# Keys of two attentions turned by 32x32 block transposes and DMAs in place of TensorE transposes

**Profiler page.** The page is one execution under the profiler, slowest core; times in us unless marked ns, Lnnn a source line. Parts: engine busy times, 40 slices in busy tenths (PEclk is TensorE's granted clock), DMA queues, the critical chain, the costliest instruction groups (busy, mean ns, idle before and its releaser), DMA issues. The chain is left out here.

```text
span 1764.4 us, 27805 instructions
## 1 busy us (share of the span) xinstructions
PE 1577.8 (89%) x9749; PEld 965.2 (55%) x9880; DVE 1102.9 (63%) x2061; ACT 1038.9 (59%) x1874; POOL 1103.4 (63%) x782
## 2 busy tenths in 40 slices
PE   2788999999999999689889999999976899999668
PEld 0366666666666654344555555555533877764323
DVE  7446666666666675582577777777744575657463
ACT  1338877777778775331365666666641486768241
POOL 6527868677686776443577877678643376657261
PEclk9898999999999999899999999999998999999879
DMA  3214555464554546500245543444441166547500
GB/s 119 113 61 104 129 106 141 89 152 127 106 140 90 115 109 130 185 22 13 95 115 134 136 130 79 133 132 96 102 90 60 46 145 143 115 84 148 170 41 24
DMA packets 245611, 188.32 MB, mean 107 GB/s; under 512 B 23729, under 2 KB 237105, under 8 KB 238305
## 3 DMA queue, kind: packets, MB, share of 16 engines
q1 hardware_dynamic: 241104, 148.27, 36.1%
q10 hardware_dynamic: 4368, 38.28, 5.9%
HBM read 76.35 MB, written 1.05 MB: 44 GB/s over the span
## 5 line engine op out<-in xcount | busy, mean ns | idle before, releaser
L926 POOL TENSOR_TENSOR l1x_probs<-l1x_exp,l1x_probs 128x768 bf16<-128x768 f32 x128 | 233.0, 1829 | 89.2 <-ACT l1x_probs L685 89.1
L926 POOL TENSOR_TENSOR l2x_probs<-l2x_exp,l2x_probs 128x512 bf16<-128x512 f32 x128 | 163.6, 1282 | 68.9 <-ACT l2x_probs L685 68.7
L677 ACT ACTIVATE l1x_exp<-psum,l1x_exp_bias,l1x_q_scale 128x768 f32<-128x768 f32 x128 | 126.6, 989 | 112.9 <-DVE l1x_exp_bias L856 112.5
L31 PE MATMUL psum<-round_weights_hi,context_T_hi 128*128 128x256 bf16 (+1 forms) x640 | 173.9, 272 | 9.7 <-PEq L1467 6.1
L677 ACT ACTIVATE l2x_exp<-l2x_exp,l2x_exp_bias 128x512 f32<-128x512 f32 x128 | 92.3, 721 | 150.4 <-DVE l2x_exp_bias L850 149.7
L854 DVE TENSOR_REDUCE l1x_score_max<-psum 128x1 f32<-128x768 f32 x128 | 121.9, 953 | 92.2 <-PE psum L33 92.1
L33 PE MATMUL psum<-round_weights_hi,context_T_lo 128*128 128x256 bf16 (+1 forms) x640 | 173.8, 272 | 0.0
L32 PE MATMUL psum<-round_weights_lo,context_T_hi 128*128 128x256 bf16 (+1 forms) x640 | 173.8, 272 | 0.0
L936 POOL TENSOR_TENSOR round_weights_lo<-round_weights,round_weights_hi 128x1024 bf16<-128x1024 f32 (+1 forms) x60 | 124.3, 2075 | 66.0 <-ACT round_weights_hi L710 65.9
L926 POOL TENSOR_TENSOR l3x_probs<-l3x_exp,l3x_probs 128x768 bf16<-128x768 f32 x64 | 116.4, 1823 | 48.5 <-ACT l3x_probs L685 48.4
L873 DVE STREAM_TRANSPOSE l1x_prob_blocks<-l1x_probs 128x768 f32<-128x768 f32 x128 | 124.2, 970 | 28.6 <-POOL l1x_probs L926 28.4
(11 more groups left out here) (379 smaller groups left out, 4747.9 us busy)
## 6 DMA issues: line engine op xcount, KB each, us to landing
l1x_pT<-l1x_prob_blocks SPq DMA_DIRECT2D x512, 96.0 KB, 2.3
l2x_pT<-l2x_prob_blocks SPq DMA_DIRECT2D x512, 64.0 KB, 2.0
l3x_pT<-l3x_prob_blocks SPq DMA_DIRECT2D x256, 96.0 KB, 2.3
round_weights<-l_qkv_dram ACTq DMA_DIRECT2D x12, 1536.0 KB, 6.0
l1x_wo_raw<-l_wo_dram ACTq DMA_DIRECT2D x7, 1024.0 KB, 8.2
l2x_wo_raw<-l_wo_dram ACTq DMA_DIRECT2D x7, 1024.0 KB, 8.3
round_weights<-l_qkv_dram SPq DMA_DIRECT2D x4, 1536.0 KB, 10.4
l3f_w_raw<-l_w_dram SPq DMA_DIRECT2D x6, 1024.0 KB, 12.8
```

Of the source, the lines that this page charges most:

```text
L31: pe.matmul(out, lh, rh, start=first, stop=False)
L677: act.activation(E[:], E[:] if self.rope else c.ps[:, lo:hi], ACT.Exp, bias=self.bias[:, i:i + 1], scale=scale, accum_out=self.sums[:, i:i ...
L926: pool.tensor_tensor(low, self.E[u % 3][:], high, ALU.subtract).then_inc(self.p_lo, 1)
```

**Starting point.**

| | before |
|---|---|
| time, median of 3 runs | 1770.67 us (1770.29 to 1772.57) |
| profiled execution, its own time | 1766.18 us |
| span of the profile | 1764.4 us |
| busy share of the span: PE, DVE, ACT, POOL | 89%, 63%, 59%, 63% |
| layer 1 attention, stretch 160 to 640 us: PE, DVE, ACT, POOL busy | 467.91, 306.39, 373.86, 356.35 us |
| layer 3 attention, stretch 1350 to 1550 us: PE, DVE, ACT, POOL busy | 188.60, 118.70, 123.44, 111.88 us |
| L500, fp32 transposes of keys on PE: layer 1, layer 3 | 96, 48 |
| L926, POOL subtraction 128x768 of the probabilities, mean | 1829 ns |
| L873, DVE transpose 128x768 of the probabilities, mean | 970 ns |
| L685, ACT 128x768 high part as words, mean | 1072 ns |
| L1021, DMA of probability blocks, 96 KB, median from issue to landing | 2.3 us |

**Computes.**

```python
kv = jnp.concatenate([context, latents], axis=1)        # 768 keys
q = (latents @ Wq).reshape(bsz, q_len, HEADS, HEAD_DIM)  # layer 1: 32 heads of 128, 8 of keys
k = (kv @ Wk).reshape(bsz, kv_len, KV_HEADS, HEAD_DIM)   # layer 3: 16 heads of 96, 4 of keys
q, k = rms_norm(q, q_norm_w), rms_norm(k, k_norm_w)      # layer 1 only
scores = jnp.einsum('bhgqd,bhkd->bhgqk', qg, k) * scale
probs = jax.nn.softmax(scores, axis=-1)
out = jnp.einsum('bhgqk,bhkd->bhgqd', probs, v)
```

**Change tried.** Layers 1 and 3 drop the six fp32 transposes per half and the reads of their results. The key rows are kept as words of high and low bf16. In layer 1 ScalarE makes the high part of the scaled rows (one operation more, slot 8) and GpSimd the low part (slot 9); in layer 3 ScalarE and VectorE make them as they read the projection. VectorE transposes the 32x32 blocks of 128x768 words (slot 10 of layer 1, slot 7 of layer 3), and four DMAs, in the queue of the probability DMAs, put them into `kT`, from which the score matmuls now read every second bf16. The features of the queries are mixed on the host to the order in which the blocks arrive, and the probability DMAs take their blocks in the new order of keys. In layer 1 the sums of the query squares stay on TensorE, as a function of their own.

```diff
-        self.turn_slots = (9, 10, 13) if rope else (9, 13)
-        self.turn_bank = 3 if rope else 5
+        self.turn_slots = (9, 10, 13) if rope else ()
+        self.key_block_slot = 10 if norm else 7
+        self.turn_bank = 3
...
     def pe_scores(self, pe, u):
-        if u % 8 == 0:
-            self.wait(pe, self.turn_lo, self.XN * H + 2)
+        if u % 8 == 0 and not self.rope:
+            self.wait(pe, self.k_turned, 64 * (H + 1))
+            self.wait(pe, self.job_dve, self.NBLK * (H + 1))
...
-            last = three(pe, c.ps[:, lo + at:lo + end], q, [w[0:HD, at:end] for w in self.kT[H % 2]], True, True)
+            last = three(pe, c.ps[:, lo + at:lo + end], q, [w[0:HD, at:end] for w in self.key_columns(H)], True, True)
...
     def act_key_rows(self, act, H):
+        self.wait(act, self.k_rows, H + 1)
+        self.wait(act, self.k_blocks, H)
+        act.activation(self.key_parts(H)[0], self.key_rows.rearrange("p i n -> p (i n)"), ACT.Copy).then_inc(self.k_hi, 1)
+
+    def key_parts(self, H):
+        return self.word_parts(self.key_words[H % len(self.key_words)][:].rearrange("p i n -> p (i n)"))
...
     def dve_block(self, dve, H, j):
+            elif not self.norm:
+                high, low = (w.rearrange("p (i n) -> p i n", i=self.KB)[:, rows, :] for w in self.key_parts(H))
+                last = dve.tensor_tensor(low, made[:, :, 0:HD], high, ALU.subtract)
...
+    def dve_key_blocks(self, dve, H):
+        if self.norm:
+            self.wait(dve, self.k_lo, H + 1)
+        else:
+            self.wait(dve, self.job_dve, self.NBLK * H + self.KVB)
+        self.wait(dve, self.k_turned, 64 * H)
+        dve.transpose(out=self.key_blocks[:].rearrange("p j i b -> p i j b"),
+                      in_=self.key_words[H % len(self.key_words)][:].rearrange("p i (j b) -> p i j b", b=32))\
+           .then_inc(self.k_blocks, 1)
...
+    def pool_key_low(self, pool, H):
+        self.wait(pool, self.k_hi, H + 1)
+        high, low = self.key_parts(H)
+        pool.tensor_tensor(low, self.key_rows.rearrange("p i n -> p (i n)"), high, ALU.subtract).then_inc(self.k_lo, 1)
...
+    def sp_keys(self, sp, H):
+        n = 32 * self.KB
+        self.wait(sp, self.k_blocks, H + 1)
+        self.wait(sp, self.scored, 8 * (H - 1))
+        for i in range(4):
+            src = self.key_blocks[32 * i:32 * i + 32].rearrange("a j k b -> a j (k b)")
+            sp.dma_start(self.kT[H % 2][0:self.HD, i * n:(i + 1) * n], src).then_inc(self.k_turned, 16)
```

More of the change, by code:

```diff
@@ L54, in __init__ @@
         self.chain_done = self.sem("chain_done")
-        self.attention_sems = {}
+        self.attention_sems, self.piece_loads = {}, []
         self.ps = ctx.enter_context(nc.psum_tensor("psum", [P, 8 * BANK], F32))
@@ L372, in __init__ @@
             "k_sq": H * norm, "k_sum": H * norm, "k_steps": 2 * H * norm, "k_rows": (norm + 2 * rope) * H,
-            "q_steps": 2 * H * norm, "q_rows": 2 * H * rope, "q_scaled": H * norm, "q_summed": H * norm,
+            "q_steps": 2 * H * norm, "q_rows": 2 * H * rope, "q_scaled": H * norm, "q_summed": H * norm, "q_sums_made": H * norm,
+            "k_hi": H * norm, "k_lo": H * norm, "k_blocks": H * (not rope), "k_turned": 64 * H * (not rope),
             "turn_made": self.XN * H, "turn_hi": self.XN * H, "turn_lo": self.XN * H,
@@ L393, in __init__ @@
         self.turn_made, self.turn_hi, self.turn_lo = s["turn_made"], s["turn_hi"], s["turn_lo"]
+        self.q_sums_made, self.k_hi, self.k_lo = s["q_sums_made"], s["k_hi"], s["k_lo"]
+        self.k_blocks, self.k_turned = s["k_blocks"], s["k_turned"]
         self.scored, self.max_done, self.bias_done, self.exp_done = (
@@ L434, in pieces_at @@
         return [p for p in range(first, first + self.job_pieces[r]) if p < 4 * self.NBLK * self.H]
-    def turns_by(self, s):
-        return sum(1 for off in self.turn_slots for h in range(self.H) if 8 * h - self.LEAD + off <= s)
     def word_parts(self, v):
@@ L479, in pe_piece @@
             last.then_inc(self.job_made, 1)
[L481 to L490, removed]
-            self.wait(pe, self.q_rows, 2 * H + k)
[L492 to L506, removed]
-        last.then_inc(self.turn_made, 1)
@@ new lines, in pe_turn @@
+    def pe_turn(self, pe, H, k):
+        c = self.c
+        self.wait(pe, self.turn_lo, 3 * H + k)
+        if k == 0:
+            self.wait(pe, self.k_rows, 2 * H + 2)
+            rows = self.key_rows[H % 2][:].rearrange("p i n -> p (i n)")
+        else:
+            self.wait(pe, self.q_rows, 2 * H + k)
+            rows = self.query_rows[k - 1][:]
+        for i in range(4):
+            last = pe.transpose(c.bank(3, P, at=i * P), rows[:, i * P:(i + 1) * P], c.ident[:])
+        last.then_inc(self.turn_made, 1)
@@ new lines, in pe_query_sums, with key_columns @@
+    def pe_query_sums(self, pe, H, s):
+        c = self.c
+        self.wait(pe, self.q_steps, 2 * H + 2)
+        self.wait(pe, self.x_done, (s - self.PV - 4) // 4)
+        for i in range(2 * GROUP):
+            for part in range(2):
+                last = pe.matmul(c.bank(5, 1, at=i), self.q_sq_parts[part][:, i * P:(i + 1) * P],
+                                 c.ones16[:, 0:1], start=part == 0, stop=part == 1)
+        last.then_inc(self.q_sums_made, 1)
+    def key_columns(self, H):
+        return self.kT[H % 2] if self.rope else self.word_parts(self.kT[H % 2][:])
@@ L511, in pe_scores @@
         H, t, h = self.unit(u)
-        if u % 8 == 0:
-            self.wait(pe, self.turn_lo, self.XN * H + 2)
-        elif u % 4 == 0:
-            self.wait(pe, self.turn_lo, self.XN * (H + 1))
+        if u % 8 == 0 and not self.rope:
+            self.wait(pe, self.k_turned, 64 * (H + 1))
+            self.wait(pe, self.job_dve, self.NBLK * (H + 1))
+        elif u % 4 == 0 and self.rope:
+            self.wait(pe, self.turn_lo, 3 * H + t + 2)
         self.wait(pe, self.max_done if self.rope else self.exp_done, u - self.SLOTS + 1)
@@ L553, in pe_output @@
             self.wait(pe, self.x_done, q)
-            if not self.rope:
-                self.wait(pe, self.turn_lo, self.turns_by(s))
             if self.norm:
@@ L582, in tensor @@
                 self.pe_value_pieces(pe, s)
+            if self.norm:
+                for H in self.half_at(s, 13):
+                    self.pe_query_sums(pe, H, s)
             for k, at in enumerate(self.turn_slots):
                 for H in self.half_at(s, at):
-                    self.pe_turn(pe, H, k, s)
+                    self.pe_turn(pe, H, k)
             for p in self.pieces_at(s):
@@ L619, in act_block @@
                 if j == 0:
-                    self.wait(act, self.turn_made, self.XN * (H - 1))
-                raw = self.key_rows[H % 2]
+                    self.wait(act, self.k_blocks, H - 1)
+                raw = self.key_parts(H)[0].rearrange("p (i n) -> p i n", i=self.KB)
             act.activation(raw[:, rows, :], made[:, :, 0:HD], ACT.Copy).then_inc(self.job_act, 1)
@@ L624, in act_block @@
                 self.wait(act, self.job_act, n + 1)
-                self.wait(act, self.turn_made, self.XN * H)
-                act.activation(self.key_rows[0][:], self.k_raw[:], ACT.Square).then_inc(self.k_sq, 1)
+                self.wait(act, self.k_turned, 64 * H)
+                act.activation(self.key_rows, self.k_raw[:], ACT.Square).then_inc(self.k_sq, 1)
             return
@@ L639, in act_block @@
             if t == 0:
-                self.wait(act, self.turn_made, self.XN * H)
+                self.wait(act, self.q_sums_made, H)
             act.activation(self.q_sq_parts[0][:, cols], made, ACT.Square).then_inc(self.job_act, 1)
@@ L648, in act_key_rows @@
         for i in range(self.KB):
-            last = act.activation(self.key_rows[0][:, i, :], self.k_raw[:, i, :], ACT.Copy, scale=self.k_scale[:, i:i + 1])
+            last = act.activation(self.key_rows[:, i, :], self.k_raw[:, i, :], ACT.Copy, scale=self.k_scale[:, i:i + 1])
         last.then_inc(self.k_rows, 1)
+        self.wait(act, self.k_rows, H + 1)
[3 more added lines that the diff above has]
+        return self.word_parts(self.key_words[H % len(self.key_words)][:].rearrange("p i n -> p (i n)"))
     def turn_target(self, H, k):
         HD, bank = self.HD, self.turn_bank
-        if self.rope and k:
+        if k:
             return (self.c.bank(bank).rearrange("p (h n) -> p h n", h=GROUP),
@@ L821, in dve_key_sums, with dve_query_sums @@
         self.wait(dve, self.k_steps, 2 * H - 1)
-        dve.reduce_sum(self.k_sums[:], self.key_rows[0][:], AX.X).then_inc(self.k_sum, 1)
+        dve.reduce_sum(self.k_sums[:], self.key_rows, AX.X).then_inc(self.k_sum, 1)
+    def dve_key_blocks(self, dve, H):
+        if self.norm:
+            self.wait(dve, self.k_lo, H + 1)
+        else:
+            self.wait(dve, self.job_dve, self.NBLK * H + self.KVB)
[3 more added lines that the diff above has]
+           .then_inc(self.k_blocks, 1)
     def dve_turn(self, dve, H, k):
```

(69 more changed lines are left out.)

**After the run.** The edit cost 0.57% of the run time.

The changed kernel takes 1781.64 us (median of 5 runs, 1778.57 to 1784.40) where the kernel before takes 1770.67 us. The ratio is 1.0057, with a 95% interval of 1.0041 to 1.0073: slower by 10 to 11 us.

A forecast was written before the change was run, and what follows sets the result against it. TensorE was taken to bound the first attention, and the third much alike. Over 24 halves, 24 us saved less 9 us surcharge gave 15; it took 14 and forecast 1757 us, range 1750 to 1766.

The forecast's parts named there:

- What else is added lies beside TensorE: Per half: additions on ScalarE, VectorE and GpSimd (GpSimd 1.83 us) cost no time; VectorE idles 3.00 us in slot 10.
- In each prologue the chain is longer, but projections of the next half cover it: At each prologue: the longer chain is hidden behind projections of the next half; no cost was put on it.
- Removing the transposes: TensorE in both attentions: four transposes with their wait 0.77 us, two later ones about 0.23; 1.0 per half, 24 in all.
- the surcharge: Score matmuls reading every second bf16: 10 ns more per 512 columns, 5 per 256; 0.37 us per half, 9 in all.
- Five steps until the scores need them: The four key DMAs of 2.3 us have five steps before the score matmuls need their data.
- The other side: ScalarE and GpSimd burst, slots 8 and 9, delays maximum and scores 1.5 us per layer 1 half: 1781 us; slower, chance 0.08.

The follow-up runs named there:

- the four kernels with words: Changed kernel (1781.64 us), and it with two weight splits two steps later (1761.93), low words on VectorE (1769.37), or both parts on VectorE (1772.44).

**Why the prediction was wrong.**

The forecast was 1757 us, faster by 14; the kernel came out at 1781.64, slower by 10 to 11. For short, "words" below is the kernel whose keys go as words through block transposes and DMAs, and "turns" the one whose keys TensorE transposes.

**The main cause** is that the two operations that the words add in layer 1, 1.07 us on ScalarE and 1.83 us on GpSimd per half, fall into the steps in which every second half also splits weights on the same two engines (about 1.04 us each on ScalarE and 2.13 us each on GpSimd). Each engine takes its work in the order of its list, so reads of the projections' PSUM banks come late, and TensorE waits: for one of these reads, `v_lo`, 15.0 us in the steady part of layer 1, where it waited 2.1 before. With only two of those weight splits moved two steps away, the changed kernel took 1761.93 us, 0.9955 of the kernel before; with the same move the kernel before gained 0.28%. TensorE's waits for `v_lo` fell to 4.0 us with it.

**The step that failed** is "What else is added lies beside TensorE", with the reading that VectorE idles 3.00 us just where it would wait for GpSimd. That was read in a single half, the one from 376 to 412 us, which has no weight splits next to its key words. In the next half, and in each second one, that idle time is 0.91 us, and right behind it VectorE waits 3.02 us for GpSimd, in the kernel before, to which no word had yet been added. Halves without splits went from 36.48 to 35.82 us, as forecast, and halves with splits from 36.99 to 38.61. The first half of the layer, which has splits of projection weights too, went from 27.88 to 35.31 us, with one wait of TensorE of 4.29 us for VectorE's read of a projection; with the two splits moved it took 30.12. The half after it made up 3.08 us of that loss.

**"In each prologue the chain is longer, but projections of the next half cover it" failed too, by less.** In the first half of layer 1, ScalarE waited 4.79 us for the key DMAs, since the squares of the next keys go into the buffer that these DMAs read:

```profile
129.98 0.84 ACT L632 ACTIVATE l1x_key_blocks<-l1x_k_raw 128x768 f32<-128x768 f32 x1 [4.79 <-DMA l1x_kT<-l1x_key_blocks]
```

With the splits moved in both, this half still took 30.12 us with words (the wait was 2.84 us) and 28.65 with turns. How much of it is the shared buffer is not shown: no run gave the squares a buffer of their own.

**Removing the transposes was sized right for layer 1, and so was the surcharge.** Forecast were 1.0 us off and 0.37 us on per half, a net gain of 0.63; 36.48 less 35.82 is 0.66. By steps: the one with four transposes falls from 4.43 to 3.68 us, the one with two from 4.27 to 4.08, and the other six grow by 0.04 to 0.06 each. The score matmuls of the kernel after now start as far apart as the value products do:

```profile
513.59 0.39 PE L31 MATMUL psum<-l1x_kT,l1x_qT_hi 128*128 128x512 bf16 x1
...
514.27 0.27 PE L31 MATMUL psum<-l1x_kT,l1x_qT_hi 128*128 128x256 bf16 x1
...
514.61 0.38 PE L31 MATMUL psum<-l1x_wo_hi,l1x_oT_hi 128*128 128x512 bf16 x1
```

Three of 512 columns take 0.68 us, 0.227 each, and three of 256 take 0.34, 0.113 each; packed keys gave 0.217 and 0.109.

**Layer 3 was oversized.** The 1.0 us per half held 0.31 us of waiting for scaled key rows, which only layer 1 has. Without it the sum is 0.69 less 0.37, or 0.32; the steady halves went from 33.84 to 33.53 us.

**"Five steps until the scores need them" was right for the key DMAs and beside the point.** Score matmuls waited for them 0.7 us, once. ScalarE, however, waited for them 10.4 us in six waits, for the buffer: besides the 4.79 us, 3.01 just ahead of the one half without splits that took 36.53 us and not 35.82. And they stand in the queue of the probability DMAs. In layer 3, VectorE's waits for those (2.0 us before) came to 4.4 us after, and with the splits moved 5.3 with words against 0.8 with turns; the layer took 2 to 3 us longer from first to last unit in spite of its faster halves. That the key DMAs cause these waits is read from the traces, and no run took them out of the queue.

**The other side was named, and at 1781 us, but with a chance of 0.08** and another path. It had the burst in the steps that make the key words hold the maximum and the scores of every half. In fact the burst holds the reads of projections, and only where splits join it. That its 1781 us came within 1 us of the measured time is luck. That the halves alternate could have been seen: the weights' low parts have 60 operations of 2075 ns in the list of groups before, and the splits' steps stand in the program.

**What the words are worth without the collision** is little: with the two splits moved in both, words took 1761.93 us and turns 1764.29, 0.13% apart. Nor do their traces place this gain in the two attentions: from its first to its last unit layer 1 is 1.4 us shorter with words, where 16 halves at 0.63 us would have been 10, and layer 3 is 3.0 us longer. Layer 1's first scores start 3.0 us earlier with words, but those starts lie between 127.9 and 130.2 us in the four kernels with words, so part of that may be chance. The Trainium skill's page "VectorE: DVE Perf Modes" (Rules for kernel authors) says to use TensorE for a 128x128 transpose where PSUM will do as its target; the two times, 0.13% apart, neither bear that out nor speak against it.

What stays open: with the two splits moved, halves with splits still take 0.78 us more than those without, and the last half but one of layer 1 takes 2.35 us more than with turns. The unmoved split of the output weights fits the first, but no run moved it.

**What to carry to other kernels.**

In a software pipeline, "the engine is idle there" must be read over the whole period of the schedule, not over one turn of it: work that comes every second turn (weight splits, loads) decides whether an added operation fits. Where engines work in order, the cost of an added operation is what comes late behind it, here a read that frees a PSUM bank, so look for what follows it in the queue when that queue is fullest. And a transfer of work off the busiest engine may need its new place in the schedule to be worth anything: the same words lost 10 us or won 8 against the kernel before, by where two other operations stood.

**What the runs showed of the hardware.**

VectorE and GpSimd held each other up where both subtract one tile in SBUF from another. In a variant in which VectorE makes both parts of the key words, its subtraction of 128x768 waited behind a GpSimd operation that had started earlier. The timeline of that kernel:

```profile
507.24 2.47 POOL L978 TENSOR_TENSOR round_weights_lo<-round_weights,round_weights_hi 128x1024 bf16<-128x1024 f32 x1
509.66 1.94 POOL L973 TENSOR_TENSOR l1x_oT_lo<-x_normed,l1x_oT_hi 128x512 bf16<-128x512 f32 x1
...
507.09 0.66 DVE L843 CAST l1x_key_words<-l1x_key_blocks 128x768 bf16<-128x768 f32 x1
507.79 2.83 DVE L845 TENSOR_TENSOR l1x_key_words<-l1x_key_blocks,l1x_key_words 128x768 bf16<-128x768 f32 x1
```

VectorE's operation takes 1.06 us in a half where GpSimd stands still, and here 2.83, ending at 510.62, about 1 us after GpSimd's first one ended at 509.71. GpSimd's second, 1.16 us elsewhere, lasts until 511.60, 0.98 us after VectorE's end. With the low part alone on VectorE, and the high part on ScalarE, the order was the other way:

```profile
506.42 2.93 POOL L978 TENSOR_TENSOR round_weights_lo<-round_weights,round_weights_hi 128x1024 bf16<-128x1024 f32 x1
...
506.30 1.11 DVE L845 TENSOR_TENSOR l1x_key_words<-l1x_key_blocks,l1x_key_words 128x768 bf16<-128x768 f32 x1
```

VectorE started 0.12 us earlier and ran its 1.11 us, and GpSimd took 2.93 instead of 2.13 us. The Trainium skill's page "SBUF — State Buffer" (SBUF: two separate sides) says that a VectorE operation with two SBUF inputs and a GpSimd operation that reads SBUF share a port pair as an exclusive lock, and the one that starts first has it for the whole instruction. These rows agree for the subtractions. They leave one thing over: GpSimd's first operation took 2.47 us and not 2.13, though it had started 0.55 us ahead of VectorE's subtraction; VectorE's copy at 507.09, with one SBUF input, was under way then. VectorE's block transposes of the key words, which have one SBUF input, showed no such lengthening: 978 to 980 ns in every half of these two kernels and of the changed kernel.
